# Two graph layers on one core: fc1's edge inputs loaded per four tiles, and a deeper gather lead in the second edge stage

## The chip, the cores and the metric

The kernel runs on one core of a Trainium2 chip. A core has five engines with instruction streams of their own: TensorE (PE in the profile, its weight loads PEld), VectorE (DVE), ScalarE (ACT), GpSimd (POOL) and SyncE (SP), and 16 DMA engines that move data between HBM and the on-chip memory. The metric is the device time of one execution in microseconds. Before the change the median of three runs is 2752.32 us (2750.56 to 2752.61).

## The reference, cut to what matters

Two graph layers over 100000 nodes and 25000 edges, each followed by a residual and a layer norm. All is float32. Per edge, the first layer computes

```
w   = relu(edge_attr_64 @ W_fc1) @ W_fc2          # layer 1: 64 inputs; layer 2: silu(edge_attr_8 @ fcW1 / sqrt 8) @ fcW2
xs, xv = (x[dst] or x[src]) @ W                   # features of the edge's node, gathered by its number
tp  = products of w, xs, xv and the edge's direction
agg = segment_sum(tp, other end of the edge)      # scatter-add into a table of 100000 rows
x   = layernorm(x + gate(agg @ W_out + x @ W_skip))
```

The product that the change touches is the first one, `edge inputs @ fc1`: 64 inputs per edge in the first layer and 8 in the second, 64 outputs in both.

## The kernel before, in words

The program has four stages, one after the other: edge stage of layer 1, node stage of layer 1, edge stage of layer 2, node stage of layer 2. An edge stage works on tiles of 128 edges. Two tiles are a pair (98 pairs, the loop of every engine), two pairs are a quad (49 quads).

Each engine's order is written out by hand; semaphores join them. For each pair in an edge stage:

- SP (`sync_edges`, L338) loads the pair's edge inputs into one of 7 buffers `hid` (L346: one DMA for each of the two tiles, rows of 128 numbers, 512 bytes), and for each quad the keys of its edges (`krow`, L351). Before the load of pair n it waits until TensorE has used pair n-7 (L344), before the keys of a quad until the comparison four quads earlier is done (L350). In the first layer SP's loop also writes zeros over the two tables that the scatters add into: 32 DMAs of 2376 KB for the first table (L336, three under way at a time), later 132 of 483 KB for the second, three after each quad's scatter.
- POOL (`pool_edges`) gathers node rows by number (L466, two indirect DMAs a pair, one for each tile) and adds finished sums into the table (L479, four indirect DMAs a quad). All gathers and scatters are one list. In front of the scatter of quad q stand all gathers up to pair `gathers_ahead + gathers_per_quad * q`: 56 + q in the first layer, 8 + 2q in the second (L214, L215). The scatter of a quad waits until that of the quad before has landed; the first waits until the table is zeroed.
- TensorE (`pe_edges`) computes fc1 (`features`, L690), turns the gathered rows (L692, L693), then the products L657, L658, transposes L667, the reductions over equal keys L680, and L701, L703, L704.
- ScalarE copies from PSUM (L793 to L821), among them the finished sums into 17 slots for the scatters (`arena`, L809). VectorE forms the edge products and compares keys.

fc1 is done so: the two tiles of a pair lie one above the other in `hid`, tile 0 in rows 0 to h-1, tile 1 in rows h to 2h-1 (h is 64 or 8). The weights `fc1[k]` have two planes of 128 rows by 128 columns, in each of which only the rows of one tile and columns 64 to 127 are not zero. Two products of 128 columns follow, one for each plane. The layers have buffers `hid` of their own, and those of the second layer and all planes are zeroed at the start by VectorE (L1125, L1127).

At the start SP loads small inputs and weights, waits until the planes are zeroed, loads fc1 for layer 1 (L433) and enters `sync_edges`.

Of the kernel before, what the change touches and what calls it, by code (L numbers as in the profile page):

```python
# [18 lines left out]
P = 128  # L19
N_NODES, N_EDGES = 100000, 25000  # L20
S, V = 64, 32
# [3 lines left out]
TILE = P  # L25
PAIRS = -(-N_EDGES // (2 * TILE))
# [15 lines left out]
QUADS = PAIRS // 2  # L42
ZERO_W = (2376, 483)
ZERO_DMAS = (TABLE * OUT0 // P // (2 * ZERO_W[0]), TABLE * OUT1 // P // (2 * ZERO_W[1]))
FIRST_ZERO1, ZERO1_PER_QUAD = 44, 3
HID_SLOTS, KEY_SLOTS, GATHERS = 7, 4, 7
GOT_SLOTS, ACC_SLOTS = 40, 17
# [56 lines left out]
def build_gnn(nc, t_in, out):  # L104
# [11 lines left out]
    with ctx:  # L116
        def sb(name, shape, dt=fp32):
            return ctx.enter_context(nc.sbuf_tensor(name, shape, dt))
# [27 lines left out]
        HIDDEN = (S, 8)  # L146
        fc1 = [sb("w_fc1_%d" % k, [P, 2, P]) for k in range(2)]
        cols_i = {n: sb(n, [P, 2 * PAIRS], i32) for n in ("src_cols", "dst_cols")}
        edge_y = sb("edge_y", [P, PAIRS, 2, 4])
        n_loads = len(wt) + 2 + 4 + len(skip_w) + 1  # L150
        R10, R96 = 10.0 ** -0.5, 96.0 ** -0.5
# [27 lines left out]
        zeros = sb("zeros", [P, ZERO_W[0]])  # L179
        edge_hid = [[sb("hid%d_%d" % (k, b), [P, TILE]) for b in range(HID_SLOTS)] for k in range(2)]  # L180
        edge_krow = [sb("krow%d" % b, [P, 4 * TILE], i32) for b in range(KEY_SLOTS)]
# [17 lines left out]
        def edge_layer(k):  # L199
            L = Layer(k)  # L200
# [12 lines left out]
            L.sums = sums0 if k == 0 else sums1  # L213
            L.gathers_ahead = 56 if k == 0 else 8  # L214
            L.gathers_per_quad = 1 if k == 0 else 2  # L215
            n = lambda x: "%s_%d" % (x, k)
            L.hid = edge_hid[k]
            L.got = [arena[:, b * 2 * ROW:(b + 1) * 2 * ROW].rearrange("p (a w) -> p a w", a=2) for b in range(GOT_SLOTS)]
# [119 lines left out]
        def sync_edges(sp, L):  # L338
            h = HIDDEN[L.k]
            zero0 = zeroed1 = 0  # L340
            for n in range(PAIRS):
                b = n % HID_SLOTS
                if n >= HID_SLOTS:
                    sp.wait_ge(L.features_up, n - HID_SLOTS + 1)  # L344
                for a in range(2):
                    sp.dma_start(L.hid[b][a * h:(a + 1) * h, :], L.hidden_dram[:, (2 * n + a) * TILE:(2 * n + a + 1) * TILE]).then_inc(hidden_loaded[b], 16)  # L346
                if n % 2 == 0:
                    q = n // 2
                    if q >= KEY_SLOTS:
                        sp.wait_ge(L.same_ready, q - KEY_SLOTS + 1)  # L350
                    sp.dma_start(edge_krow[q % KEY_SLOTS][:, :].rearrange("p (a w) -> p a w", a=2),  # L351
                                 L.key_rows[n:n + 2, :].unsqueeze(0).to_broadcast((P, 2, 2 * TILE))).then_inc(krow_loaded[q % KEY_SLOTS], 16)
                if L.k == 0 and n >= 1:
                    while zero0 < min(n, ZERO_DMAS[0]):
                        if zero0 == 0:
                            sp.wait_ge(s_zero_tile, 1)
                        if zero0 >= ZERO_SLOTS:
                            sp.wait_ge(s_zeroed[0][zero0 % ZERO_SLOTS], 16 * (zero0 // ZERO_SLOTS))
                        zero_part(sp, 0, zero0)
                        zero0 += 1  # L360
                if L.k == 0 and n >= FIRST_ZERO1:
                    quads = (n - FIRST_ZERO1) * 3 // 5
                    if zeroed1 < quads:
                        zero_after(sp, zeroed1)
                        zeroed1 += 1
            if L.k == 0:
                for q in range(zeroed1, QUADS):
                    zero_after(sp, q)
# [54 lines left out]
        def _(sp):  # L423
# [7 lines left out]
            sp.wait_ge(s_skip_zero, 1)  # L431
            for a in range(2):
                sp.dma_start(fc1[0][a * S:(a + 1) * S, a, S:2 * S], t_in["fc1_0"]).then_inc(s_setup, 16)  # L433
            sync_edges(sp, layers[0])
# [209 lines left out]
        def pe_edges(pe, L):  # L644
# [38 lines left out]
            def features(t):  # L683
                if t >= 1:
                    pe.wait_ge(L.lhs_ready, t)
                pe.wait_ge(gathered[t % GATHERS], 32 * filled(L.k, PAIRS, GATHERS, t))
                pe.wait_ge(hidden_loaded[t % HID_SLOTS], 32 * filled(L.k, PAIRS, HID_SLOTS, t))
                got = L.got[t % GOT_SLOTS]
                for a in range(2):
                    mm(pH[:, a * TILE:(a + 1) * TILE], fc1[L.k][:, a, :], L.hid[t % HID_SLOTS][:, :], start=True, stop=True)  # L690
                for a in range(2):
# [192 lines left out]
        def _(act):  # L884

            act.wait_ge(s_skip_zero, 1)
            for a in range(2):
                act.dma_start(fc1[1][8 * a:8 * (a + 1), a, S:2 * S], t_in["fc1_1"]).then_inc(s_setup, 16)
                act.dma_start(wt["fc2_in_s_1"][a * S:(a + 1) * S, :], t_in["fc2_in_s_1"][(1 - a) * S:(2 - a) * S, :]).then_inc(s_setup, 16)
# [229 lines left out]
        def _(dve):  # L1119
# [4 lines left out]
            for w in fc1:  # L1124
                last = v.memset(w[:, :, :], 0.0)  # L1125
            for t in edge_hid[1]:
                last = v.memset(t[:, :], 0.0)  # L1127
            last.then_inc(s_skip_zero, 1)
# [92 lines left out]
```

## Time and profile before

| what | value |
|---|---|
| median of three runs | 2752.32 us |
| the profiled execution | 2753.19 us, span 2750.9 us |
| PE busy | 2372.9 us (86% of the span) |
| PEld busy | 2253.6 us (82%) |
| DVE busy | 2132.7 us (78%) |
| ACT busy | 1712.2 us (62%) |
| POOL busy | 2198.2 us (80%) |
| mean granted TensorE clock | 0.952 of full speed |
| HBM traffic over the span | 235 GB/s |

The span is the time between the first and the last instruction of the profiled execution; 2.3 us lie around it. The busy shares are means over four stages with different limits, so they don't say what holds a stage up. POOL's gathers and scatters are long for what they move: L479 takes 1623 ns on POOL on the average and L466 1006 to 1059 ns, because the engine prepares 128 row addresses for each.

### The profile page before, as it was taken

Reading aid. Unit: us, or ns where it says so; the run is one execution under the profiler, and the core shown is the slowest. Engines: PE = TensorE matmul, PEld = TensorE weight load, DVE = VectorE, ACT = ScalarE, POOL = GpSimd, SP = SyncE. Lnnn points to the kernel's source line nnn. Section 1 sums busy time; section 2 is a strip of 40 time slices with the busy share of each in tenths; the row PEclk is TensorE's granted clock in tenths of the full one; section 3 lists DMA queues with packets and bytes.
Section 4 is the critical chain, followed back from the end, with each engine's and each line's share of the span. In section 5 each row is a group of like instructions: output and inputs, shape, how many; then the busy total and the mean of one; then the engine's idle time right before and its main releaser. Section 6 shows DMA issues by size and latency. Waiting matters only on the chain. (4 is left out here: it accounts for less than half of the span.)

```text
span 2750.9 us, 59960 instructions
## 1 busy us (share of the span) xinstructions
PE 2372.9 (86%) x17836; PEld 2253.6 (82%) x17836; DVE 2132.7 (78%) x9263; ACT 1712.2 (62%) x3891; POOL 2198.2 (80%) x2335
## 2 busy tenths in 40 slices
PE   5889999866656999999996898888884999999997
PEld 5889999865546999999996888788884888888886
DVE  5767888644325999999996766666763999999998
ACT  3444555322224999999994444444442899999998
POOL 7842667777666999999996888888885889888987
PEclk9999999988777999999998999999997999999999
DMA  9997898976987999999983445444446899999994
GB/s 360 411 413 248 179 208 204 202 157 131 257 171 214 350 350 349 350 350 351 350 301 93 76 72 77 73 72 76 73 68 181 284 317 318 313 321 318 318 317 170
DMA packets 324849, 649.40 MB, mean 236 GB/s; under 512 B 41264, under 2 KB 146736, under 8 KB 316336
## 3 DMA queue, kind: packets, MB, share of 16 engines
q1 hardware_dynamic: 248144, 576.92, 61.7%
q0 software_dynamic: 75264, 67.79, 17.2%
q8 instruction: 145, 2.38, 0.4%
q14 instruction: 176, 1.44, 0.2%
q10 hardware_dynamic: 1120, 0.88, 0.1%
HBM read 338.00 MB, written 307.42 MB: 235 GB/s over the span
## 5 line engine op out<-in xcount | busy, mean ns | idle before, releaser
L479 POOL DMA_INDIRECT sums<-arena,sidx x392 | 636.0, 1623 | 294.3 <-issue 181.1
L757 PE MATMUL wide<-w_skip_s,same 128*128 128x96 f32 (+1 forms) x3136 | 590.5, 270 | 81.7 <-DVE arena L1111 81.4
L758 PE MATMUL wide<-w_skip_v,same 128*128 128x96 f32 x3136 | 629.6, 283 | 0.0
L877 ACT ACTIVATE arena<-arena,node_shift,node_rstd 128x160 f32<-128x160 f32 x1372 | 603.3, 509 | 14.2 <-POOL node_shift L614 9.0
L757 PEld LDWEIGHTS wide<-w_skip_s,same 128*128 128x128 f32 x3136 | 486.9, 192 | 121.5 <-issue 121.1
L758 PEld LDWEIGHTS wide<-w_skip_v,same 128*128 128x128 f32 x3136 | 478.3, 193 | 0.0
L499 POOL TENSOR_TENSOR node_rstd<-node_varp,minus_half 128x4 f32<-128x4 f32 x392 | 398.7, 1017 | 80.7 <-ACT node_varp L844 49.6
L793 ACT ACTIVATE wx<-wide 128x896 f32<-128x896 f32 (+1 forms) x196 | 164.4, 839 | 394.4 <-PE wide L658 394.4
L862 ACT ACTIVATE same<-wide 128x1024 f32<-128x1024 f32 x392 | 394.1, 1006 | 16.7 <-PE wide L740 16.7
L1024 DVE BATCH_NORM_STATS2 node_stats<-arena 128x6 f32<-128x160 f32 x1568 | 389.1, 307 | 0.1
L739 PE MATMUL wide<-ident,arena 128*128 128x128 f32 x1568 | 366.6, 274 | 10.8 <-DMA arena<-in_x_rows 9.9
L740 PE MATMUL wide<-ident,arena 128*128 128x128 f32 x1568 | 366.6, 274 | 0.0
L680 PE MATMUL wide<-msg,same 128*128 128x192 f32 (+1 forms) x1960 | 326.7, 313 | 3.1 <-DVE msg L1008 2.0
L690 PE MATMUL wide<-hid,w_fc 128*128 128x128 f32 x784 | 134.5, 297 | 220.5 <-issue 158.6
L690 PEld LDWEIGHTS wide<-hid,w_fc 128*128 128x128 f32 x784 | 113.8, 202 | 240.0 <-issue 219.3
L680 PEld LDWEIGHTS wide<-msg,same 128*128 128x128 f32 x1960 | 294.2, 190 | 4.2 <-DVE msg L1008 2.6
L514 POOL TENSOR_TENSOR arena<-arena 128x640 f32<-128x640 f32 x196 | 280.9, 1433 | 14.1 <-ACT arena L855 12.6
L1100 DVE SCALAR_TENSOR_TENSOR wide<-wide,by_cos,arena 128x160 f32<-128x160 f32 x784 | 242.5, 376 | 52.1 <-POOL by_cos L585 50.7
L657 PE MATMUL wide<-w_fc_in_s,hsT 128*128 128x288 f32 (+1 forms) x784 | 264.1, 419 | 4.5 <-ACT xvT L821 4.5
L466 POOL DMA_INDIRECT arena<-in_x_rows,dst_cols x196 | 207.6, 1059 | 58.1 <-issue 56.5
L608 POOL TENSOR_TENSOR arena<-arena,by_sin 128x640 f32<-128x640 f32 x196 | 246.1, 1256 | 3.9
L466 POOL DMA_INDIRECT arena<-x_rows,src_cols x196 | 197.2, 1006 | 63.8 <-issue 58.2
(112 smaller groups left out, 5300.9 us busy)
## 6 DMA issues: line engine op xcount, KB each, us to landing
sums<-zeros SPq DMA_DIRECT2D x32, 2376.0 KB
arena<-sums SPq DMA_DIRECT2D x196, 384.0 KB, 5.7
sums<-zeros SPq DMA_DIRECT2D x132, 483.0 KB
arena<-in_x_rows SPq DMA_DIRECT2D x196, 322.0 KB, 5.3
x_rows<-arena SPq DMA_DIRECT2D x196, 322.0 KB, 4.5
arena<-x_rows SPq DMA_DIRECT2D x196, 322.0 KB, 4.5
arena<-sums SPq DMA_DIRECT2D x196, 322.0 KB, 4.9
out_rows<-arena SPq DMA_DIRECT2D x196, 320.0 KB, 3.6
```

The lines of the kernel that those rows point to most:

```text
L466: gp.indirect_dma_start(L.got[b][:, a, :], None, L.rows, bass.IndirectOffsetOnAxis(ap=L.gather_key[:, 2 * n + a:2 * n + a + 1], axis=0)).t ...
L479: gp.indirect_dma_start(L.sums, bass.IndirectOffsetOnAxis(ap=L.sidx[:, 4 * q + tile:4 * q + tile + 1], axis=0), L.acc[q % ACC_SLOTS][:, po ...
L499: nc.gpsimd.tensor_tensor(node_rstd[b][:, :], node_varp[b][:, :], minus_half[:, 0:J], ALU.pow).then_inc(L.rstd_ready, 1)
L514: gp.tensor_tensor(node_y[b][:, :, :], node_y[b][:, :, :], L.x[b16][:, :, 0:D], ALU.add).then_inc(L.y_ready, 1)
L680: last = mm(C[:, pos, :], same[:, at:at + TILE], msg[:, a, :], start=a == tile, stop=a == 3)
L739: nc.tensor.transpose(xt[:, j * P:(j + 1) * P], x[:, j, 0:P], ident[:, :])
L740: last = nc.tensor.transpose(xt[:, (J + j) * P:(J + j + 1) * P], x[:, j, D - P:D], ident[:, :])
L757: mm(o[:, j, 0:so], xT[:, j * P:(j + 1) * P], ws[:, 0:so], start=not summed, stop=not summed)
L758: last = mm(o[:, j, so:so + V3], xT[:, (J + j) * P:(J + j + 1) * P], wv[:, :], start=not summed, stop=not summed or j % 2 == 1)
L862: f(node_xT[b][:, :], xt_psum[b][:, 0:XT], ACT.Copy).then_inc(L.xt_ready, 1)
L877: last = f(res[:, j, :], y[:, j, :], ACT.Identity, bias=node_shift[b][:, j:j + 1], scale=node_rstd[b][:, j:j + 1])
L1024: last = nc.vector.bn_stats(node_stats[:, j, :], node_y[t.slot(Y_RING)][:, j, :])
```

## The change

- `hid` now holds a quad: 64 (or 8) rows of 512 numbers, loaded by one DMA in runs of 2 KB. There are 4 such buffers in place of 7 for a pair, and both layers share them. The load of quad q waits until TensorE has used pair 2q-7, as the load of pair 2q did.
- `fc1[k]` is one plane of 64 (or 8) rows. One product of 256 columns serves a pair. The zeroing of the planes shrinks, that of `hid` is gone, and two small weight loads become one in each layer.
- In the second edge stage `gathers_ahead` is 12 pairs in place of 8; the number of gathers and scatters is the same.

```diff
-HID_SLOTS, KEY_SLOTS, GATHERS = 7, 4, 7
+HID_SLOTS, KEY_SLOTS, GATHERS = 4, 4, 7
...
-        fc1 = [sb("w_fc1_%d" % k, [P, 2, P]) for k in range(2)]
+        fc1 = [sb("w_fc1_%d" % k, [HIDDEN[k], P]) for k in range(2)]
...
-        edge_hid = [[sb("hid%d_%d" % (k, b), [P, TILE]) for b in range(HID_SLOTS)] for k in range(2)]
+        edge_hid = [sb("hid%d" % b, [S, 4 * TILE]) for b in range(HID_SLOTS)]
...
-            L.gathers_ahead = 56 if k == 0 else 8
+            L.gathers_ahead = 56 if k == 0 else 12
...
-                b = n % HID_SLOTS
-                if n >= HID_SLOTS:
-                    sp.wait_ge(L.features_up, n - HID_SLOTS + 1)
-                for a in range(2):
-                    sp.dma_start(L.hid[b][a * h:(a + 1) * h, :], L.hidden_dram[:, (2 * n + a) * TILE:(2 * n + a + 1) * TILE]).then_inc(hidden_loaded[b], 16)
                 if n % 2 == 0:
                     q = n // 2
+                    if q >= HID_SLOTS:
+                        sp.wait_ge(L.features_up, 2 * (q - HID_SLOTS) + 2)
+                    sp.dma_start(L.hid[q % HID_SLOTS], L.hidden_dram[:, 2 * n * TILE:(2 * n + 4) * TILE]).then_inc(hidden_loaded[q % HID_SLOTS], 16)
...
-            for a in range(2):
-                sp.dma_start(fc1[0][a * S:(a + 1) * S, a, S:2 * S], t_in["fc1_0"]).then_inc(s_setup, 16)
+            sp.dma_start(fc1[0][:, S:2 * S], t_in["fc1_0"]).then_inc(s_setup, 16)
...
-                pe.wait_ge(hidden_loaded[t % HID_SLOTS], 32 * filled(L.k, PAIRS, HID_SLOTS, t))
+                pe.wait_ge(hidden_loaded[t // 2 % HID_SLOTS], 16 * filled(L.k, QUADS, HID_SLOTS, t // 2))
...
-                for a in range(2):
-                    mm(pH[:, a * TILE:(a + 1) * TILE], fc1[L.k][:, a, :], L.hid[t % HID_SLOTS][:, :], start=True, stop=True)
+                mm(pH, fc1[L.k][:, :], L.hid[t // 2 % HID_SLOTS][:, t % 2 * 2 * TILE:(t % 2 + 1) * 2 * TILE], start=True, stop=True)
...
             for w in fc1:
-                last = v.memset(w[:, :, :], 0.0)
-            for t in edge_hid[1]:
-                last = v.memset(t[:, :], 0.0)
+                last = v.memset(w[:, :], 0.0)
```

SP's first DMAs, before. `w_fc_0` is fc1 of layer 1, `zeros` the source of the table's zeros.

```order
L430 DMA w_fc_in_s<-in_fc_in_s 64x288 x2
L433 DMA w_fc_0<-in_fc_0 64x64 x2
L346 DMA hid_0<-in_hidden_in 64x128 x2
L351 DMA krow<-in_src_rows 128x512
L346 DMA hid_1<-in_hidden_in 64x128 x2
L336 DMA sums<-zeros 256x1x2376
L346 DMA hid_2<-in_hidden_in 64x128 x2
L351 DMA krow<-in_src_rows 128x512
L336 DMA sums<-zeros 256x1x2376
L346 DMA hid_3<-in_hidden_in 64x128 x2
L336 DMA sums<-zeros 256x1x2376
```

The same place after the change.

```order
L427 DMA w_fc_in_s<-in_fc_in_s 64x288 x2
L429 DMA w_fc_0<-in_fc_0 64x64
L345 DMA hid<-in_hidden_in 64x512
L348 DMA krow<-in_src_rows 128x512
L336 DMA sums<-zeros 256x1x2376
L345 DMA hid<-in_hidden_in 64x512
L348 DMA krow<-in_src_rows 128x512
L336 DMA sums<-zeros 256x1x2376 x2
```

Ahead of the first zeros SP issues three DMAs (one of fc1, `hid`, keys) where it issued seven, and from the second quad on two DMAs of zeros stand together.

POOL at the first scatters of the second edge stage and at its last ones, before. `src_cols` marks a gather, `sidx` a scatter.

```order
L466 DMA arena<-x_rows,src_cols 128x161 x16
L479 DMA sums<-arena,sidx 101376x161 x4
L466 DMA arena<-x_rows,src_cols 128x161 x4
...
L479 DMA sums<-arena,sidx 101376x161 x4
L466 DMA arena<-x_rows,src_cols 128x161 x4
L479 DMA sums<-arena,sidx 101376x161 x16
```

The same two places after the change.

```order
L462 DMA arena<-x_rows,src_cols 128x161 x24
L475 DMA sums<-arena,sidx 101376x161 x4
L462 DMA arena<-x_rows,src_cols 128x161 x4
...
L475 DMA sums<-arena,sidx 101376x161 x4
L462 DMA arena<-x_rows,src_cols 128x161 x4
L475 DMA sums<-arena,sidx 101376x161 x24
```

Eight gathers have moved from the last quads to the front of the first scatter, and the last six quads' scatters stand together where it was four.

## Rows read from the trace of the kernel before

**Rows 1.** Busy time by stretch; columns: stretch, each engine's busy us, clock, DMA share, GB/s

```profile
0.00:252.00 252.00, 207.59 (x1399) 193.73 (x1400) 169.69 (x616) 107.08 (x244) 138.30 (x131) 0.99 0.97 385
252.00:843.00 591.00, 453.48 (x2931) 431.67 (x2929) 330.85 (x1199) 211.56 (x462) 427.54 (x285) 0.88 0.81 179
843.00:1459.00 616.00, 593.16 (x5080) 586.04 (x5080) 594.39 (x3136) 541.28 (x1175) 568.64 (x590) 0.98 0.95 333
1459.00:2112.00 653.00, 561.60 (x3788) 524.59 (x3788) 433.46 (x1764) 267.58 (x590) 511.50 (x392) 0.96 0.48 78
```

**Rows 2.** Timeline, POOL, first scatter: start, us, instruction, [idle before, releaser]

```profile
252.76 1.67 POOL L479 DMA_INDIRECT sums<-arena,sidx  x1 [75.23 <-issue]
```

**Rows 3.** Waits, stretch 0 to 830: us in total, times, longest

```profile
POOL sums L479 <- DMA sums<-arena,sidx: 78.6, 25, 7.0
```

**Rows 4.** Timeline, POOL, start of the second edge stage

```profile
1459.88 1.08 POOL L466 DMA_INDIRECT arena<-x_rows,src_cols  x1 [4.36 <-DMA x_rows<-arena]
...
1478.99 1.38 POOL L466 DMA_INDIRECT arena<-x_rows,src_cols  x1 [0.30 <-issue]
1491.28 1.63 POOL L479 DMA_INDIRECT sums<-arena,sidx  x1 [10.91 <-ACT arena L809]
```

**Rows 5.** Timeline, POOL, first scatter of quads 43, 45, 46, 47 and 48

```profile
2045.79 1.62 POOL L479 DMA_INDIRECT sums<-arena,sidx  x1 [0.30 <-PE wide L693]
...
2071.36 1.75 POOL L479 DMA_INDIRECT sums<-arena,sidx  x1 [0.30 <-issue]
...
2081.45 1.55 POOL L479 DMA_INDIRECT sums<-arena,sidx  x1 [2.68 <-DMA sums<-arena,sidx]
...
2094.86 1.55 POOL L479 DMA_INDIRECT sums<-arena,sidx  x1 [6.25 <-DMA sums<-arena,sidx]
...
2104.61 1.55 POOL L479 DMA_INDIRECT sums<-arena,sidx  x1 [2.60 <-DMA sums<-arena,sidx]
```

**Rows 6.** Timeline, SP, at the end of the second edge stage

```profile
2081.00 7.45 SPq L381 DMA_DIRECT2D arena<-x_rows  x14
```

**Rows 7.** Timeline, ACT, the stage's last finished sums

```profile
2090.88 0.44 ACT L809 ACTIVATE arena<-wide 128x322 f32<-128x322 f32 x1 [1.73 <-DMA sums<-arena,sidx]
```

**Rows 8.** Timeline, SP, first loads and first zeros

```profile
5.38 1.18 SPq L433 DMA_DIRECT2D w_fc<-in_fc  x2
6.61 1.41 SPq L346 DMA_DIRECT2D hid<-in_hidden_in  x2
8.06 0.59 SPq L351 DMA_DIRECT2D krow<-in_src_rows  x1
...
9.84 0.60 SPq L336 DMA_DIRECT2D sums<-zeros  x1
```

**Rows 9.** Busy time by stretch, columns as in rows 1

```profile
7.40:9.80 2.40, 0.00 (x0) 0.00 (x0) 1.17 (x5) 0.00 (x0) 2.04 (x1) 1.00 0.47 130
```

**Rows 10.** DMA queues, 50 to 225: packets, MB, share of 16 engines

```profile
DMA packets 16761, 72.21 MB, mean 413 GB/s; under 512 B 2810, under 2 KB 7403, under 8 KB 10456
...
q1 hardware_dynamic: 12529, 64.80, 90.6%
```

**Rows 11.** DMA queues, 900 to 1400

```profile
DMA packets 71471, 174.96 MB, mean 350 GB/s; under 512 B 7930, under 2 KB 7930, under 8 KB 71385
...
q1 hardware_dynamic: 71385, 173.97, 98.6%
```

**Rows 12.** Timeline, PE, one pair of the second edge stage

```profile
1703.58 0.61 PE L690 MATMUL wide<-hid,w_fc 128*128 128x128 f32 x4
1704.03 0.27 PE L692 MATMUL wide<-ident,arena 128*128 128x128 f32 x1
...
1706.48 0.62 PE L657 MATMUL wide<-w_fc_in_s,hsT 128*128 128x256 f32 x2
1706.94 0.36 PE L658 MATMUL wide<-w_in_v,xvT 96*128 96x96 f32 x2
```

**Rows 13.** Costliest groups of the page: busy, mean ns, idle before

```profile
L690 PEld LDWEIGHTS wide<-hid,w_fc 128*128 128x128 f32 x784 | 113.8, 202 | 240.0 <-issue 219.3
```

## What I predict, before the changed kernel has run

> **What bounds the kernel now.** I read the busy time by stretch first, because the four stages have different limits [rows 1]. The borders are 252, 843, 1459 and 2112 us. Then POOL's timeline and the table of waits, since POOL's list of gathers and scatters crosses both edge stages, and SP's timeline and the DMA queues for the stretch in which the DMA engines are full.
>
> First edge stage, first part (0 to 252). The DMA engines are busy 0.97 of the time at 385 GB/s [rows 1]: they write the first table's zeros. POOL has issued its 56 pairs of gathers and then idles for 75.23 us, until the first scatter starts at 252.76 [rows 2]. What ends this part is the zeroing, not TensorE.
>
> Second part (252 to 843). 49 quads of scatters go out in 591 us, 12.1 us each, PE is busy only 453 us and POOL 428 us; the DMA share is 0.81 [rows 1]. A scatter waits for the landing of the one before: 78.6 us in 25 waits [rows 3]. So POOL's chain (issue, then landing) sets the end, and TensorE is ahead of it: 17 quads at most, by the slots for finished sums.
>
> Second edge stage (1459 to 2112). PE is busy 562 of 653 us [rows 1]. POOL is counted busy 512 us, but the count leaves out 0.30 us of issue before each of its 392 indirect DMAs (the bracket in a usual row, such as the one at 2045.79 [rows 5]); 392 x 0.30 = 118 us, so together 630 of 653 us are taken. The rest, 23 us, is in a few places: 4.36 us ahead of the first gather and 10.91 us ahead of the first scatter [rows 4], and 2.68, 6.25 and 2.60 us ahead of the last three quads' scatters [rows 5]. POOL's list bounds this stage.
>
> The node stages (843 to 1459, and from 2112) hold nothing that the change touches; each starts when the last scatter has landed, and moves as a block.
>
> **The change part by part.**
>
> *Twelve pairs ahead in the second edge stage.* Before: 16 gathers are issued from 1459.88; the last starts at 1478.99 and takes 1.38, so it ends at 1480.37; then 10.91 us of idling until the first quad's sums are there at 1491.28 [rows 4]. One gather costs (1478.99 - 1459.88) / 15 = 1.27 us from start to start. Eight more take 10.2 us and end at 1490.6; with 0.30 us of issue POOL is ready at 1490.9, before 1491.28. The first scatter's time is set by TensorE's work on quad 0, which doesn't change. So the eight hide wholly in the idle time. From there to the scatter of quad 43 the list has the same instructions as before, and that scatter starts at 2045.79 as before [rows 5]. After it the lists differ: before, eight gathers and the scatters of five more quads; now the scatters alone. From the first scatter of quad 45 to that of quad 48 is 2104.61 - 2071.36 = 33.25 us for three steps without gathers between: two of about 9.9 (10.09 and 9.75), and one of 13.41, whose wait of 6.25 us [rows 5] falls in the 14 loads of the next stage (issued from 2081.00 on, 322 KB each) [rows 6]. Now there are five such steps from quad 43 to 48: 33.25 + 2 x 9.9 = 53.1 us, and quad 48 starts at 2098.9, which is 5.7 us sooner. In other words, 10.2 us are hidden, and two more landings of about 2.6 us are laid bare, less rounding. The 14 loads come with TensorE's last pairs: 9.6 us after the last gather's end before, so now at about 2055.4, and again they fall on one landing. Quad 48's sums were copied at 2090.88 [rows 7], 19.5 us after the last gather; now at 2065.3, long before they are wanted. Bounds for this part: if all five landings took 6.25 us, 5 x 6.25 - 11.53 = 19.7 us would stand against 10.2, 9.5 us slower; if none of the waits grew, 10.2 faster. I take -5.7.
>
> *fc1 as one product.* Two products of 128 columns take 1704.03 - 1703.58 = 0.45 us on TensorE's timeline; the nearest row to one of 256 columns is L657 with 256, 1706.94 - 1706.48 = 0.46 us [rows 12]. Time goes by columns, not by products: no gain per pair, -0.1 to +0.1 us. It lies beside POOL's list in both edge stages in any case, where TensorE has 590 - 453 and 653 - 562 us to spare [rows 1]. I take 0; if that cover were gone, 196 pairs x 0.1 = 20 us either way.
>
> *The start.* SP's first zeros went out at 9.84 [rows 8]. Ahead of them fell away one load of fc1 (half of 1.18), one of the first pair's two `hid` loads (half of 1.41), and the next pair's two. What is left: 5.38 + 0.59 + 0.71 + 0.59 and the small gaps between, 7.4 us. So zeros start 2.4 us sooner. In that stretch the DMA engines were busy 0.47 [rows 9], so the work that can move in is 0.53 x 2.4 = 1.3 us; as the engines are full from there to 252, the first scatter comes 1.3 us sooner. Bounds 0 and 2.4. I take -1.3.
>
> *Runs of 2 KB.* A quad had 4 x 64 packets of 512 bytes and has 64 of 2 KB, the bytes are equal. What a packet costs beside its bytes isn't a row. From the two queue rows, with cost = a per packet and b per MB: 12529 a + 64.80 b = 0.906 x 16 x 175 us = 2537 us, and 71385 a + 173.97 b = 0.986 x 16 x 500 = 7888 us [rows 10, 11]. That gives b = 33.6 us per MB and a = 0.0285 us. By it a quad saves 192 x 0.0285 / 16 = 0.34 us of all engines, and the some 20 quads loaded before 252 save 6.8 us. This is an upper bound: the same queues moved 413 GB/s where 7403 of 16761 packets were under 2 KB, and 350 where only 7930 of 71471 were [rows 10, 11], so short packets cost less than such a fit says and something else slows the second stretch. The lower bound is 0. I take a third, -2.3, nearer to the lower end for that reason. In the part after 252 the other 29 quads load the engines up to 9.9 us less, but only the landings that POOL waits for matter, 78.6 of 591 us [rows 1, 3]: at most 1.3, I take -0.5.
>
> The packets of 512 bytes can be weighed against a rule too: the Trainium skill (DMA: Bandwidth & Descriptors, Specifications) puts the least transfer for line rate at 512 B. By the rule the runs of 2 KB bring nothing, and the sum would be 2.8 us less; by the fit above they bring up to 8.1.
>
> *SP's waits.* In the old order the wait at an odd pair came right behind one for keys that is later anyway; the new loads wait where those of the even pair did. Behind SP's waits stand the zeros. In the first part these wait for their own landings, and the earlier hid of an odd pair can only help. I take 0.
>
> *Sum* against the profiled execution: 5.7 + 1.3 + 2.3 + 0.5 = 9.8 us off 2753.19 us, 2743.4. The median of the runs lies 0.9 us under the profiled one: 2742.5 us, 0.36% faster.
>
> **The rivals.**
>
> *A. Only the gather lead pays.* 512-byte rows were no burden and the earlier zeros are lost in the mixed traffic of the first 25 us. For it: the 413 GB/s. Against it: engines that are full until the first scatter give back what is saved. Time: 2752.3 - 5.7 = 2746.6.
>
> *B. Only the first stage pays.* The first scatter is pushed back, or the bare landings eat the rest. For it: 0.4 us of room between 1490.9 and 1491.28. Against it: two of three landings were 2.6. Time: 2752.3 - 4.1 = 2748.2.
>
> *C. Short packets cost what the fit says.* Then the first stage gives 1.3 + 6.8 + 1.3 = 9.4. Time: 2752.3 - 5.7 - 9.4 = 2737.2.
>
> *D. Slower: the scatter chain of the first edge stage meets the zeros of the second table differently.* SP now issues a quad's inputs in one DMA, and everything behind it has moved. After each scatter three DMAs of zeros go out, and the next quad's scatter waits if they hold its predecessor's landing back; that happened 25 times, 3.1 us each [rows 3]. Nothing in the order fixes how many of the 48 steps are hit. With five more it costs 15.7 us: 2742.5 + 15.7 = 2758.2. It decides from more than three further waits on (3 x 3.1 = 9.4 us, my whole gain). Against it: the DMAs are fewer and nothing was added.
>
> *E. TensorE is the bound of the second edge stage by its weight loads.* Per pair two of four weight loads go, 0.202 us each [rows 13]: over 98 pairs 39.6 us, if they were the limit. The time would be 2752.3 - 39.6 - 4.1 = 2708.6. Against it: POOL's taken time of 630 us is greater than PE's 562.
>
> The rule behind E is the Trainium skill's (Perfetto Trace Analysis, Identifying the Most-Contended Engine): the engine with the highest occupancy is optimized first, TensorE judged by its weight loads. There PEld has 525 us and POOL 512 in this stage, so by the rule TensorE comes first; the row disagrees once POOL's issue time is added.
>
> *F. Neither part moves the end.* 2752.
>
> **How the numbers follow.** Likeliest as worked out 0.46; A 0.20; B 0.10; C 0.10; D 0.08; E 0.02; F 0.04. A difference below 0.2% (5.5 us) can't be told from none, so faster means below 2746.8 and slower above 2757.8. Faster: nearly all of the likeliest (0.44), half of A, C and E: 0.66. Slower: D, 0.08. Same: 0.26. The forecast's own range is 2737 to 2748. The range for 8 in 10 takes in C and A and most of B: 2735 to 2751.
>
> **What would show it.** Right: POOL's idle time ahead of the second edge stage's first scatter falls from 10.91 us to under 1; its time stays 31.4 us after the first gather; five waits for a landing at the end, one of them long; the stage is 5 to 6 us shorter. The first scatter of all starts at 249 in place of 252.76. Between first scatter and node stage the length stays within 3 us of 590. The fc1 row takes 0.46 us. Wrong: a second stage shorter by more than 10 us (E), a chain of the first stage longer by more than 9 us (D), or first zeros at 7.4 us with the first scatter still at 252 (A).

## The result: a little slower, and the profile after

| | before | after |
|---|---|---|
| median, both kernels run in turn on one chip, 11 runs each | 2751.57 us | 2758.6 us |
| ratio, 95% interval | | 1.0024 [1.0013, 1.0035] |
| the profiled execution, its span | 2753.19, 2750.9 us | 2756.22, 2754.2 us |

I had forecast 2742.5 us; the changed kernel takes 16 us more than that. Its engines on the page:

```profile
span 2754.2 us, 58873 instructions
PE 2416.5 (88%) x17444; PEld 2206.8 (80%) x17444; DVE 2130.6 (77%) x9256; ACT 1711.3 (62%) x3891; POOL 2205.5 (80%) x2335
```

PE does fewer products than before and is busy 43.6 us longer (2372.9 before), though its weight loads, PEld, are busy 46.8 us less. That is the first sign. The stretches of [rows 1], after:

```profile
0.00:252.00 252.00, 216.23 (x1346) 188.58 (x1347) 168.00 (x610) 108.05 (x247) 144.92 (x132) 0.99 0.97 385
252.00:843.00 591.00, 467.40 (x2788) 411.58 (x2786) 331.36 (x1199) 210.40 (x459) 422.93 (x282) 0.88 0.81 179
1459.00:2112.00 653.00, 584.22 (x3592) 504.13 (x3592) 433.59 (x1764) 267.51 (x590) 511.88 (x390) 0.95 0.48 78
```

PE's busy time grows by 8.6, 13.9 and 22.6 us in the three stretches that compute fc1. The pair of [rows 12], on PE and PEld, start of the second edge stage:

```profile
1524.95 0.69 PE L685 MATMUL wide<-hid,w_fc 8*128 8x256 f32 x2
1525.58 0.33 PE L687 MATMUL wide<-ident,arena 128*128 128x128 f32 x1
...
1530.65 0.69 PE L685 MATMUL wide<-hid,w_fc 8*128 8x256 f32 x2
...
1524.95 0.29 PEld L685 LDWEIGHTS wide<-hid,w_fc 8*128 8x128 f32 x2 [0.17 <-issue]
1525.57 0.14 PEld L687 LDWEIGHTS wide<-ident,arena 128*128 128x128 f32 x1 [0.33 <-issue]
```

From the start of fc1 to that of the next instruction it is 0.63 us, where it was 0.45 [rows 12]. The last two rows say where it goes: the weights of L687 (128 rows) start to load only at 1525.57, when the product on 8 rows is nearly through (its row ends at 1525.64, and the ends of products are modelled) and 0.33 us after the weight load before them ended; fc1's own weights come after 0.17 us without a load. Pair to pair it is 1530.65 - 1524.95 = 5.70 us; before, pairs in the same stretch stood 5.37 apart:

```profile
1511.86 0.61 PE L690 MATMUL wide<-hid,w_fc 128*128 128x128 f32 x4
...
1517.23 0.61 PE L690 MATMUL wide<-hid,w_fc 128*128 128x128 f32 x4
```

Not every product with fewer rows does this. L654 stands on 96 rows between products on 128, and its weights follow those of L653 without a gap, before and after:

```profile
1528.01 0.30 PEld L653 LDWEIGHTS wide<-w_fc_in_s,hsT 128*128 128x128 f32 x2
1528.34 0.41 PEld L654 LDWEIGHTS wide<-w_in_v,xvT 96*128 96x128 f32 x2
```

In the first edge stage (64 rows) it is the same:

```profile
399.98 0.70 PE L685 MATMUL wide<-hid,w_fc 64*128 64x256 f32 x2
...
406.55 0.70 PE L685 MATMUL wide<-hid,w_fc 64*128 64x256 f32 x2
```

6.57 us, and before:

```profile
400.84 0.61 PE L690 MATMUL wide<-hid,w_fc 128*128 128x128 f32 x4
...
407.07 0.61 PE L690 MATMUL wide<-hid,w_fc 128*128 128x128 f32 x4
```

6.23 us. So a pair costs 0.33 us more, 65 us of TensorE over 196 pairs. Where these reach the end shows on POOL: the first scatter of all, and of the second edge stage the first gather, the last one ahead of the first scatter, that scatter, and four of the last quads' scatters.

```profile
250.00 1.75 POOL L475 DMA_INDIRECT sums<-arena,sidx  x1 [68.89 <-ACT arena L804]
...
1461.39 1.08 POOL L462 DMA_INDIRECT arena<-x_rows,src_cols  x1 [4.36 <-DMA x_rows<-arena]
...
1490.76 0.95 POOL L462 DMA_INDIRECT arena<-x_rows,src_cols  x1 [0.30 <-issue]
1497.25 1.63 POOL L475 DMA_INDIRECT sums<-arena,sidx  x1 [5.55 <-ACT arena L804]
...
2067.21 1.55 POOL L475 DMA_INDIRECT sums<-arena,sidx  x1 [2.62 <-DMA sums<-arena,sidx]
...
2080.38 1.55 POOL L475 DMA_INDIRECT sums<-arena,sidx  x1 [6.03 <-DMA sums<-arena,sidx]
...
2090.10 1.55 POOL L475 DMA_INDIRECT sums<-arena,sidx  x1 [2.60 <-DMA sums<-arena,sidx]
...
2109.57 1.55 POOL L475 DMA_INDIRECT sums<-arena,sidx  x1 [2.61 <-DMA sums<-arena,sidx]
```

The sums of quad 0 now come 35.9 us after the first gather, not 31.4 [rows 4]; POOL idles 5.55 us there, less than the 10.91 before and more than the under 1 that I expected. From these starts I take the parts of the table below: the first scatter of all; the first stage's chain (its first scatter to its last) with the waits for a landing in it; the second stage's first gather to its first scatter with the idle time ahead of that scatter; its chain; POOL's mean gather after its first scatter. Idle times and waits are those beyond the usual 0.30 us of issue. A chain ends with its last scatter's end. The node stage between takes 612 to 614 us in every kernel.

| kernel | first scatter | chain 1 (waits) | to scatter 2 (idle) | chain 2 | gather, us | span |
|---|---|---|---|---|---|---|
| before | 252.8 | 593.2 (79) | 31.4 (10.6) | 620.5 | 1.007 | 2750.9 |
| after | 250.0 | 599.3 (85) | 35.9 (5.3) | 619.4 | 1.028 | 2754.2 |
| **session 1** lead of 12 only | 252.9 | 579.8 (63) | 33.5 (2.6) | 615.1 | 1.012 | 2732.8 |
| after with lead of 8 | 249.8 | 589.3 (74) | 35.7 (15.2) | 625.9 | 1.033 | 2750.6 |
| after, 128 rows | 249.1 | 587.5 (67) | 31.1 (0.1) | 613.6 | 1.008 | 2734.3 |
| the same, lead of 8 | 249.9 | 584.8 (69) | 30.7 (10.2) | 619.4 | 1.006 | 2734.8 |
| **session 2** 128 rows, extra product | 249.7 | 599.5 (85) | 33.5 (2.4) | 625.1 | 1.060 | 2759.1 |
| 64 rows, then 128 | 249.8 | 596.3 (84) | 30.6 (0.0) | 614.8 | 1.009 | 2743.1 |
| 128 rows, fading lead | 249.5 | 585.5 (66) | 30.9 (0.0) | 613.8 | 1.008 | 2732.7 |
| two products, few rows | 249.6 | 598.7 (87) | 36.9 (6.0) | 617.6 | 1.026 | 2755.3 |
| **session 3** after again | 249.6 | 584.8 (76) | 36.8 (6.2) | 619.5 | 1.025 | 2742.2 |
| after, 128 rows, again | 249.4 | 583.1 (66) | 31.8 (0.0) | 614.7 | 1.009 | 2732.6 |
| before again | 253.0 | 579.8 (62) | 32.0 (11.7) | 618.4 | 1.001 | 2732.9 |
| after, key comparison narrow | 249.5 | 585.3 (78) | 36.0 (4.8) | 616.2 | 1.003 | 2736.7 |

Each session is one chip and one set of runs of the kernel before; the first two rows stand by themselves. The first stage's chain differs by 13 us between two profiles of the kernel before, so differences in it are read only within a session.

### The profile page after: what moved, and what is told of

The parts are those of the page before. It is cut to its first block and busy times, and to the rows that moved or that the text cites. A ratio compares the mean times of both kernels' runs of the same rounds, so it can differ in the third digit from the quotient of the medians.

```text
span 2754.2 us, 58873 instructions
## 1 busy us (share of the span) xinstructions
PE 2416.5 (88%) x17444; PEld 2206.8 (80%) x17444; DVE 2130.6 (77%) x9256; ACT 1711.3 (62%) x3891; POOL 2205.5 (80%) x2335
## 5 line engine op out<-in xcount | busy, mean ns | idle before, releaser
L872 ACT ACTIVATE arena<-arena,node_shift,node_rstd 128x160 f32<-128x160 f32 x1372 | 603.2, 509 | 13.6 <-POOL node_shift L610 8.8
L676 PE MATMUL wide<-msg,same 128*128 128x192 f32 (+1 forms) x1960 | 326.7, 313 | 3.1 <-DVE msg L1003 2.0
L676 PEld LDWEIGHTS wide<-msg,same 128*128 128x128 f32 x1960 | 294.2, 190 | 4.2 <-DVE msg L1003 2.6
L685 PE MATMUL wide<-hid,w_fc 64*128 64x256 f32 (+1 forms) x392 | 142.8, 446 | 163.5 <-issue 110.7
L653 PE MATMUL wide<-w_fc_in_s,hsT 128*128 128x288 f32 (+1 forms) x784 | 265.2, 421 | 4.5 <-ACT xvT L816 4.5
L734 PEld LDWEIGHTS wide<-ident,arena 128*128 128x128 f32 x1568 | 233.5, 149 | 11.1 <-issue 11.1
```

Of the source, the lines that this page charges most:

```text
L653: mm(pWX[:, a, 0:end], edge_hsT[t % 2][:, a * TILE:(a + 1) * TILE], fc2_in_s[:, :], start=True, stop=True)
L676: last = mm(C[:, pos, :], same[:, at:at + TILE], msg[:, a, :], start=a == tile, stop=a == 3)
L734: nc.tensor.transpose(xt[:, j * P:(j + 1) * P], x[:, j, 0:P], ident[:, :])
L872: last = f(res[:, j, :], y[:, j, :], ACT.Identity, bias=node_shift[b][:, j:j + 1], scale=node_rstd[b][:, j:j + 1])
```

## The experiments

### Session 1: the two parts apart, and fc1 on 128 rows

**The lead alone.** The kernel before with one line changed:

```diff
-            L.gathers_ahead = 56 if k == 0 else 8
+            L.gathers_ahead = 56 if k == 0 else 12
```

> The kernel before, with the lead of 12 pairs in the second edge stage as its only change. Theory R (the product on 64 or 8 rows is what spoils the change): TensorE's pair stays at 5.37 us there, the first scatter comes 31.4 us after the first gather as before, POOL's idle time ahead of it is under 1 us, and the whole is 4 to 6 us faster than before (ratio 0.998). Theory G (the deeper lead itself spoils it, by two more bare landings and slower gathers): the first scatter comes later than 31.4 us after the first gather, and the whole is 0 to 4 us slower. First edge stage as before, 593 us between its first scatter and its last.

Measured: 2733.27 us against 2738.49, ratio 0.9978 [0.9961, 0.9994]. In the medians the lead gives about what the prediction gave it, 5.2 us. In the profile the first scatter came 33.5 us after the first gather and not 31.4, with 2.6 us of idling ahead of it, on pairs as fast as before; the granted clock came back late there, as shown further down.

**Everything but the lead.** The changed kernel with

```diff
-            L.gathers_ahead = 56 if k == 0 else 12
+            L.gathers_ahead = 56 if k == 0 else 8
```

> The changed kernel with the lead back at 8 pairs: only the loads by four tiles and the product on 64 or 8 rows. Theory R: a pair of TensorE in the second edge stage takes 5.70 us as in the changed kernel, the first scatter comes 35 to 36 us after the first gather, POOL idles some 15 us ahead of it, and the whole is slower than the changed kernel by about 5 us, 10 us or more slower than before (ratio 1.004). Theory G: this kernel is 3 us faster than before, since the first stage's zeroing ends 2.8 us sooner.

Measured: 2754.72 us, ratio 1.0061 [1.0042, 1.0079]. The loss is in the other part.

**fc1 on 128 rows.** The changed kernel, with `hid` and fc1's plane 128 rows high and the rows that hold no input zeroed once. Loads by four tiles and the one product of 256 columns stay.

```diff
-        fc1 = [sb("w_fc1_%d" % k, [HIDDEN[k], P]) for k in range(2)]
+        fc1 = [sb("w_fc1_%d" % k, [P, P]) for k in range(2)]
...
-        edge_hid = [sb("hid%d" % b, [S, 4 * TILE]) for b in range(HID_SLOTS)]
+        edge_hid = [sb("hid%d" % b, [P, 4 * TILE]) for b in range(HID_SLOTS)]
...
-            L.hid = [t[0:HIDDEN[k], :] for t in edge_hid]
+            L.hid = edge_hid
...
+            for t in edge_hid:
+                v.memset(t[S:P, :], 0.0)
```

> The changed kernel with both operands of fc1 widened to 128 rows (the weights' further rows are zeros, rows 64 to 127 of the inputs are zeroed once): loads by four tiles, one product of 256 columns and the lead of 12 stay. Theory R: fc1 to the next weight load takes 0.46 us, not 0.62, a pair 5.37 us, the first scatter of the second edge stage comes 31 us after the first gather, and the whole is 5 to 9 us faster than before (ratio 0.997). Rival L (the loads by four tiles lengthen the first stage's chain of scatters): the chain stays near 599 us and the whole is at most 2 us faster than before.

Measured: 2734.41 us, ratio 0.9982 [0.9965, 0.9999]: 4.1 us faster than before, a little less than the 5 to 9 expected. PE and PEld in it:

```profile
1512.55 0.59 PE L685 MATMUL wide<-hid,w_fc 128*128 128x256 f32 x2
1512.98 0.27 PE L687 MATMUL wide<-ident,arena 128*128 128x128 f32 x1
...
1517.91 0.59 PE L685 MATMUL wide<-hid,w_fc 128*128 128x256 f32 x2
...
1517.78 0.33 PEld L685 LDWEIGHTS wide<-hid,w_fc 128*128 128x128 f32 x2
1518.13 0.14 PEld L687 LDWEIGHTS wide<-ident,arena 128*128 128x128 f32 x1
```

0.43 us to the next instruction and 5.36 from pair to pair; the weight load of L687 follows that of L685 at once (1517.78 + 0.33 = 1518.11), under the running product. So it isn't the 256 columns: one product of them costs what two of 128 cost, if it stands on 128 rows. Against this kernel the 0.34 us a pair of the changed one lie in three places: 0.10 us from L676 to fc1 (1.47 against 1.37), 0.20 from fc1 to L687 (0.63 against 0.43), 0.05 from L687 to L688 (0.16 against 0.11).

**The same with the lead of 8** (the one line of the second kernel on top of the third).

> As the one before with the lead at 8 pairs. Theory R: 0 to 3 us faster than the kernel before (the zeroing of the first table ends 2 to 3 us sooner, all else as before), and 5 us slower than with the lead of 12. Rival L: 3 us slower than before, since the first stage's chain of scatters takes 599 us in place of 593.

Measured: 2740.74 us, ratio 1.0007 [0.9991, 1.0023], where 0 to 3 us faster than before was expected; the interval reaches that. Two pairs of kernels now differ in one thing. In the lead, on 128 rows: 2740.74 - 2734.41 = 6.3 us; in the profiles the second stage up to its last scatter falls from 30.7 + 619.4 to 31.1 + 613.6, 5.4 us. In the rows of fc1, at a lead of 8: 2754.72 - 2740.74 = 14.0 us. What is left of the change, the loads by four tiles with one product, gives nothing that can be measured (1.0007 on lead 8, and 0.9982 beside 0.9978 on lead 12).

### Session 2: is it the time, the rows, or the number of products, and in which stage?

**128 rows, and the time put back as work.** A product of 196 columns, overwritten by the real one, ahead of it:

```diff
+                mm(pH[:, 0:196], fc1[L.k][:, :], L.hid[t // 2 % HID_SLOTS][:, t % 2 * 2 * TILE:t % 2 * 2 * TILE + 196], start=True, stop=True)
                 mm(pH, fc1[L.k][:, :], L.hid[t // 2 % HID_SLOTS][:, t % 2 * 2 * TILE:(t % 2 + 1) * 2 * TILE], start=True, stop=True)
```

> The 128-row kernel with the lead of 12, in which each pair computes the first 196 columns of fc1 once more ahead of the full product: 0.33 us of TensorE work a pair, as long as what the product on 64 or 8 rows adds, but with the array at work and no change of rows. Theory P (any 0.33 us a pair does it): as the changed kernel, 5.70 us a pair, POOL's gathers after the first scatter 1.03 us on the average, second edge stage from first gather to last scatter 655 us, the whole 10 us slower than the 128-row kernel. Theory C (the array standing still also keeps the granted clock low longer at the stage's start): full clock comes back 12 to 13 us after the first gather as in the 128-row kernel, not 21, the first scatter comes 32 to 33 us after it, not 35.9, and the whole lies between the two.

Measured: 2759.6 us against 2742.65, ratio 1.0060 [1.0041, 1.0078]. Its pairs take 5.69 us. So 0.33 us a pair costs time as work on 128 rows too, and POOL's list doesn't cover all of it. But neither theory has the size: the whole is 23.6 us slower than the 128-row kernel with the fading lead below (2736.02, same session), where one theory said 10 and the other less. The rows cost 14 us in sessions 1 and 3, but 21 in the one run of the last kernel of session 2, so part of that size may lie in the session. It is no copy of the changed kernel either: its first scatter of the second stage comes after 33.5 us, not 36 to 37, and its gathers are the longest of all (1.060 us). Why they are is not shown.

**64 rows in the first edge stage, 128 in the second.**

```diff
+                rows = S if L.k == 0 else P
-                mm(pH, fc1[L.k][:, :], L.hid[t // 2 % HID_SLOTS][:, t % 2 * 2 * TILE:(t % 2 + 1) * 2 * TILE], start=True, stop=True)
+                mm(pH, fc1[L.k][0:rows, :], L.hid[t // 2 % HID_SLOTS][0:rows, t % 2 * 2 * TILE:(t % 2 + 1) * 2 * TILE], start=True, stop=True)
```

> The 128-row kernel with the lead of 12, with fc1 of the first layer back on 64 rows and that of the second on 128. If TensorE's 0.33 us a pair costs nothing in the first edge stage, where the chain of scatters sets the end: as the 128-row kernel within 3 us, a pair of the first stage 6.56 us in place of 6.23. If it is paid there too: 4 us or more slower than the 128-row kernel.

Measured: 2741.76 us, ratio 1.0001 [0.9986, 1.0016]; pairs 6.56 us in the first stage, 5.36 in the second. The second stage is as good as on 128 rows in both (30.6 and 614.8); the first stage's chain is 596.3 us, 11 more than in the next kernel, which differs ahead of that point in nothing but these rows. So the first edge stage, too, seems to pay for its slower pairs: 5.7 us in the medians, 2741.76 against 2736.02, each of the two ratios known to 0.0015 (4 us).

**A lead that fades.** On 128 rows, the gathers of the second stage spread so that the lead is used up towards the end:

```diff
-                while done < min(PAIRS, L.gathers_ahead + L.gathers_per_quad * q):
+                while done < min(PAIRS, L.gathers_ahead + (q if L.k == 0 else 86 * q // 45)):
```

> The 128-row kernel whose lead in the second edge stage starts at 12 pairs and falls to 8 by quad 45 (the gathers up to pair 12 + 86 q / 45 stand ahead of the scatter of quad q), so that gathers stand between the scatters up to quad 45 again. If the two further bare landings (2.3 us each) are what the lead of 12 gives back: three waits at the end in place of five, the second edge stage 4 to 5 us shorter than with the plain lead of 12 (640 us from first gather to last scatter), the whole 10 us faster than the kernel before (ratio 0.996). If TensorE runs short of gathers: waits for sums ahead of the last scatters, and no gain.

Measured: 2736.02 us, ratio 0.9980 [0.9966, 0.9995]. The waits for a landing at the end fall from 16.4 us in five to 11.5 in three, as expected, but POOL's mean scatter grows from 1.600 to 1.616 us (1.600 in the 128-row kernel of session 1), 3 us over 196 of them, and the chain is as long as without it (613.8 and 613.6). No gain, where 4 to 5 us were expected.

**Two products of 128 columns, on few rows.**

```diff
-                mm(pH, fc1[L.k][:, :], L.hid[t // 2 % HID_SLOTS][:, t % 2 * 2 * TILE:(t % 2 + 1) * 2 * TILE], start=True, stop=True)
+                rows = HIDDEN[L.k]
+                for a in range(2):
+                    mm(pH[:, a * TILE:(a + 1) * TILE], fc1[L.k][0:rows, :], L.hid[t // 2 % HID_SLOTS][0:rows, (t % 2 * 2 + a) * TILE:(t % 2 * 2 + a + 1) * TILE], start=True, stop=True)
```

> Loads by four tiles, lead of 12, fc1 as two products of 128 columns on 64 or 8 rows. If the price belongs to going into and out of a product on fewer rows (once a pair): a pair 5.70 us in the second edge stage, as with one product. If each such product pays: 6.0 us. If it was the 256 columns: 5.37 us.

Measured: one run, 2757.05 us (before: 2742.65). Its PE:

```profile
1525.51 0.71 PE L687 MATMUL wide<-hid,w_fc 8*128 8x128 f32 x4
1526.14 0.33 PE L689 MATMUL wide<-ident,arena 128*128 128x128 f32 x1
...
1531.22 0.71 PE L687 MATMUL wide<-hid,w_fc 8*128 8x128 f32 x4
```

0.63 us again, for two products as for one, and 5.71 us from pair to pair, as expected if the price is paid once a pair. The run is 21 us above the 128-row kernel of session 2 (2736.02). The price is not per product; it is paid once for going to fewer rows and coming back.

### Session 3: both kernels again, and VectorE's part

**The changed kernel, the 128-row kernel and the kernel before on one chip**, each as it was.

> The changed kernel unaltered, beside the 128-row kernel on the same chip. Theory R: 0.4% slower than the 128-row kernel (11 us), 0.2% slower than the kernel before; first edge stage's chain near 597 us.

> The 128-row kernel with the lead of 12 unaltered: 0.2% faster than the kernel before, chain of the first edge stage near 586 us, second edge stage 645 us from first gather to last scatter.

> The kernel before, for a second profile of it. Its chain of scatters in the first edge stage was 593 us in one profile and, in the kernel with the lead alone changed, whose first stage is the same, 580. If it varies from run to run by that much, a third value lies between 579 and 594; if the step from fast to slow pairs of TensorE (6.23 to 6.56 us) matters, it stays under 594.

Measured: 2748.04 us, 1.0038 [1.0025, 1.0051]; 2734.40 us, 0.9982 [0.9966, 0.9997]; and one run of the kernel before, 2735.40, beside a median of 2738.02. Changed and 128-row kernel are 13.6 us apart in the medians and 9.6 in their profiles: 5.0 up to the first scatter of the second stage, 4.8 in its chain, 1.7 in the first stage's chain, and 2.0 back in the last stage and roundings. The first stage's chain is 584.8 us in the changed kernel, not near 597 as expected; in session 3 slower pairs lengthen it by hardly 2 us. The kernel before has a chain of 579.8 us this time, inside the ranges of both of its theories, so it doesn't say whether such a chain varies by itself or with the pairs.

**VectorE's key comparison made narrow in the second edge stage.** The gathers are longer where pairs are slower; the comparisons over 512 keys are the widest VectorE work beside them. This kernel is the changed one, and leaves out the part of the comparison past the first 8 keys, from the third quad on.

```diff
-                    last = v.tensor_scalar(same[:, at:at + cols], edge_krow[b][:, 0:cols], L.key[:, 4 * q + a:4 * q + a + 1], None, ALU.is_equal)
+                    wide_cols = cols if L.k == 0 or q < 2 else 8
+                    last = v.tensor_scalar(same[:, at:at + wide_cols], edge_krow[b][:, 0:wide_cols], L.key[:, 4 * q + a:4 * q + a + 1], None, ALU.is_equal)
```

> The changed kernel, in whose second edge stage VectorE's key comparisons that feed the reduction are made on 8 columns in place of 128 to 512 (from the third quad on, so the sums aren't the reference's). POOL's gathers took 1.007 us on the average there before and 1.028 in the changed kernel. If it is these comparisons beside which the preparation of a gather takes longer: gathers at most 0.98 us, scatters 1.59 or less, a quad 12.7 us in place of 13.0. If not: 1.02 to 1.03 as before.

Measured: one run, 2738.69 us, beside 2748.04 for the changed kernel. POOL's groups from 1498 us to the end of the second stage, in the changed kernel (of the first comparison), in the one with the extra product, and in this one (mean ns ahead of the second bar):

```profile
L475 POOL DMA_INDIRECT sums<-arena,sidx x194 | 312.8, 1613 | 79.3 <-issue 56.4 <-DMA sums<-arena,sidx 16.5 <-ACT arena L804 6.2
L462 POOL DMA_INDIRECT arena<-x_rows,src_cols x172 | 176.7, 1027 | 52.4 <-issue 50.3 <-DMA sums<-arena,sidx 1.2 <-DVE geos L957 0.9
```

```profile
L462 POOL DMA_INDIRECT arena<-x_rows,src_cols x172 | 182.3, 1060 | 52.4 <-issue 50.9 <-DMA sums<-arena,sidx 1.5
```

```profile
L475 POOL DMA_INDIRECT sums<-arena,sidx x191 | 309.0, 1618 | 73.2 <-issue 55.5 <-DMA sums<-arena,sidx 16.5 <-PE wide L688 0.9
L462 POOL DMA_INDIRECT arena<-x_rows,src_cols x168 | 168.6, 1003 | 51.2 <-issue 50.3 <-DMA sums<-arena,sidx 0.6 <-DVE geos L958 0.3
```

A gather falls from 1027 to 1003 ns, as short as before the change (1.001 to 1.012 us), and the chain by 3.3 us against the changed kernel of the same session (whose gathers took 1.025); a scatter does not fall (1613 and 1618). Expected were at most 0.98 us for a gather and 1.59 for a scatter, if the comparisons were the cause; both were missed. That bears on a rule of the Trainium skill (SBUF — State Buffer, SBUF: two separate sides): GpSimd and VectorE take turns at one pair of ports, and while some VectorE instructions hold it GpSimd cannot write the descriptors of a DMA. The rows agree in direction, with 24 ns of a gather. They don't show it to be the growth that the change brought, as the comparisons were as wide before it and no kernel with fast pairs was run with them narrow; and why a scatter is up to 0.01 us longer with slower pairs stays open.

## Why the prediction was wrong, step by step

**The step that failed: "I take 0" for fc1 as one product, bounds -0.1 to +0.1 us a pair.** It measured +0.33 us a pair in both edge stages, outside the bounds; from fc1's start to the next product it is 0.63 us, where I expected 0.46. The price was read from a row with the new number of columns, L657 with 256 [rows 12], but that row stands on 128 rows, while the change took fc1 from 128 rows to 64 and 8. L657's price is right for 256 columns on 128 rows, as the 128-row kernels show (5.36 us a pair, 5.37 before). The quantity that the change moved besides the columns, the rows, had no row in my working. It had a rule of the Trainium skill (TensorEngine Tiling (Array Packing), Key Properties): changing the tiling mode drains TensorE. Taking the product on 64 or 8 rows as such a mode, the trace agrees: the next weight load starts only about when the product ends, once per pair, 0.63 us after fc1's start for one product or two; the product on 96 rows shows nothing of the kind.

**Its cover failed too.** I wrote that the pair "lies beside POOL's list in both edge stages in any case", and priced the loss of that cover at 196 x 0.1 = 20 us. With the measured size that worst case is 65 us. What arrived at the end is 13.6 to 14.0 us (same session, changed against 128-row kernel), and 21 in the single run of session 2, so most of the 65 us was covered after all, but not all of it. It arrived in three places:

- *The start of the second edge stage*, 4.5 to 5 us. "The first scatter's time is set by TensorE's work on quad 0, which doesn't change": the first half is right, and so the second fails, as this work did change. The idle time before a first scatter is not slack of TensorE; TensorE is what POOL waits for there. Some 2 us are the slower pairs themselves. The rest goes with the granted clock. Stretches of 5 us, from 10 us after the first gather on, before (columns as in rows 1):

```profile
1469.90:1474.90 5.00, 3.88 (x21) 3.34 (x20) 2.81 (x13) 1.78 (x4) 3.79 (x4) 0.80 0.30 68
1474.90:1479.90 5.00, 4.98 (x39) 4.63 (x38) 4.79 (x20) 2.89 (x6) 3.91 (x4) 1.00 0.28 66
```

  and in the changed kernel:

```profile
1471.40:1476.40 5.00, 3.87 (x12) 2.44 (x11) 3.59 (x17) 1.78 (x4) 3.79 (x4) 0.50 0.31 69
1476.40:1481.40 5.00, 5.00 (x19) 3.82 (x18) 2.32 (x11) 1.56 (x3) 3.85 (x4) 0.50 0.29 66
1481.40:1486.40 5.00, 5.00 (x28) 4.40 (x27) 2.89 (x11) 2.12 (x6) 3.78 (x4) 0.83 0.29 68
```

  Before, the clock is back at its full level (2.4 GHz) 12.0 us after the first gather; in the changed kernel it stays at the half level (1.2 GHz) for about 22 us. With the same 0.33 us a pair as work on 128 rows it is back earlier:

```profile
1472.10:1477.10 5.00, 3.88 (x14) 2.97 (x13) 2.65 (x13) 1.78 (x4) 3.92 (x4) 0.57 0.30 69
1477.10:1482.10 5.00, 5.00 (x32) 4.58 (x33) 3.59 (x16) 2.27 (x5) 3.80 (x4) 1.00 0.28 66
```

  That kernel's first scatter comes after 33.5 us, the changed kernel's after 35.9 (36.8 again): about 2.4 to 3.3 us for the clock, and 33.5 - 31.1 = 2.4 for the pairs (of which some is clock again, back 14.4 us after the first gather against 12.2). The kernel with the lead alone had its clock back only after 18 us and 33.5 us to the scatter, without slower pairs; so the clock's return moves by itself as well, and the two shares are rough.

- *POOL's chain of the second edge stage*, 5 to 6.5 us (625.9 against 619.4 at a lead of 8, 619.5 against 614.7 at 12). Every instruction there is as before, but a gather takes 1.025 to 1.033 us in place of 1.001 to 1.012, and a scatter up to 0.01 more. That is the whole of it: 180 gathers x 0.027 + 196 scatters x 0.007 = 6.2 us of 6.5 at a lead of 8, and 172 x 0.016 + 196 x 0.010 = 4.7 of 4.8 at 12. I had taken POOL's durations as given; they stretch with what runs beside them. TensorE did run nearer to POOL's pace: its wait ahead of fc1 between 1600 and 1900, before and after, was

```profile
PE wide L690 <- issue: 36.2, 22, 2.0
```

```profile
PE wide L685 <- issue: 15.3, 12, 1.9
```

  But the kernel with the extra product waited 21.2 us there and had longer gathers than either, so this nearness is not what stretches them. Beyond what the narrow comparison shows, the cause stays open.

- *The first edge stage.* The chain is longer with slower pairs in each session: by 2 to 10 us in the first, 11 to 14 in the second, 2 to 6 in the third, and the 64-row kernel puts some 5.7 us on it in the medians (2741.76 against 2736.02). The direction is the same each time, the size isn't fixed. The waits for landings in the changed kernel, of [rows 3]:

```profile
POOL sums L475 <- DMA sums<-arena,sidx: 69.7, 23, 6.9
```

  That is what the profile puts down to the landing; with idle times in the same place, ahead of a quad's first scatter, that it puts down to an ACT or DVE instruction it is 85 us, as in the table (79 before, counted in the same way). TensorE itself was not waited for: in the changed kernel and the 128-row one the finished sums of every quad lay ready 35 us or more before its scatter. Why a landing is waited for longer when TensorE is slower is not shown by any run, and stays open.

**What was right.** The lead: -5.7 forecast, -5.2 to -6.3 in the medians and -5.4 in the profiles on 128 rows; five waits for a landing at the end with one long of 6.03 us; and on 128 rows an idle time of 0.1 us ahead of the first scatter, as forecast. The start: zeros at 7.51 us (7.4 forecast), and the window of [rows 9] filled,

```profile
7.51 0.59 SPq L336 DMA_DIRECT2D sums<-zeros  x1
```

```profile
7.40:9.80 2.40, 0.00 (x0) 0.00 (x0) 0.32 (x2) 0.00 (x0) 2.20 (x2) 1.00 0.95 250
```

0.95 in place of 0.47. The first scatter of all comes at 249.1 to 250.0 in every kernel with the new loads and at 252.8 to 253.0 without: about 3 us sooner (2.8 to 3.9), 3.6 forecast. No run parts its two terms, the earlier start and the longer runs.

**What was right and yet brought nothing.** Those 3 us don't show in the medians: the 128-row kernel, which has them, is at 0.9982, and the lead alone at 0.9978, with intervals of 0.0017 to each side. The chain behind was not shorter; it measured 585 to 588 us beside 580 in that session, and 583.1 beside 579.8 in the third. Whether it gives the 3 us back or merely varies, these runs can't tell. That is rival A, which I gave 0.20.

**The rivals.** D had the right time, 2758.2, with another mechanism: more waits for the second table's zeros, from SP's new order. The 128-row kernels have this same order and no such loss, so D falls, and its number was right by luck; the first stage's chain was 6 us longer, not more than 9. B falls, as the lead pays. E falls: two weight loads went and TensorE became slower. C falls: with it the first scatter of all would have come 8.1 us sooner, and it came 3. The sum with the measured sizes: -5.4 for the lead, 0 for the loads, +13.6 to +14.0 for fc1's rows, +8 us, and 7.0 were measured.

The version that beats both is the changed kernel with fc1 on 128 rows, or the kernel before with the lead alone: 0.2% faster than before, which is the lead.

## What to carry to other kernels

When a change alters two properties of an instruction (here columns and rows), price it from a row that has both, or give it a wide bound, and look at what the instruction behind it must wait for: a product on 64 or 8 rows between products on all 128 kept off the weight load that used to run under it, one on 96 rows did not. Fewer instructions and less busy weight-load time don't mean less time; an operand padded with zero rows can be the cheaper one. Idle time ahead of the first result of a stage is no cover for the engine that makes this result.

## What the runs showed of the hardware that I had not expected

- A float32 product on 64 or 8 rows amid products on 128 costs 0.33 us each time TensorE goes to it and back, the same for both heights, and on 8 rows for one or two products in a row. Products on 96 rows in the same pair show no gap in the weight loads.
- After the node stage the granted clock came back to full 11.3 to 12.8 us after the first gather in most kernels with 128 rows, after 18 in one of them, after 14.4 with the extra product, and after 21.5 to 23.5 in all four kernels with 8 rows.
- GpSimd's indirect DMAs of equal shape took 1.001 to 1.060 us in the mean, in kernels that differ in TensorE's fc1, the lead and VectorE's key comparison; over 180 gathers that is 11 us.
